# First attention's last tile: operands of the subtraction and multiplication, order of the exponentials, place of residual and weight pieces

### What is the reference?

```python
def _L0_xattn_ref(query, key, value, Wq, bq, Wk, bk, Wv, bv, Wo, bo):
    B, S, D, H = (2, 1024, 512, 16)
    DK = D // H
    q = (query @ Wq + bq).reshape(Bq, Sq, H, DK)
    k = (key @ Wk + bk).reshape(Bq, Sk, H, DK)
    v = (value @ Wv + bv).reshape(Bq, Sk, H, DK)
    scores = jnp.einsum('bqhd,bkhd->hbqk', q, k) / np.sqrt(DK)
    attn = jax.nn.softmax(scores.reshape(H * Bq, Sq, Sk), axis=0).reshape(H, Bq, Sq, Sk)
    out = jnp.einsum('hbqk,bkhd->bqhd', attn, v).reshape(Bq, Sq, H * DK)
    return out @ Wo + bo
...
x = x + _L0_xattn_ref(_layernorm(x), ctx_1024, ctx_1024, ...)
x = x + _L0_attn_ref(_layernorm(x), ...)
x = x + _L0_ffn_ref(_layernorm(x), ...)
```

### What was edited?

In the last tile VectorE subtracts `m_all` (SBUF) from pieces 0, 1, 2 singly and 3 and 4 together, GpSimd pieces 5, 6, 7 singly. The exponentials go in the order 0, 5, 1, 2, 6, 3, 7, 4, and the sums follow it. The reciprocal goes to `r_last`, a part of `extra` in SBUF, and is not copied to PSUM; both engines multiply by it, and it no longer waits for GpSimd's multiplications of tile 14. GpSimd does the low part of the first chunk of the output weight ahead of tile 14's multiplications, VectorE the other three after the last multiplication. The residual products of rows 3 and 1 go before and after the first attention products, `keep_warm` is gone, and `out_first` comes one group later.

```diff
--- before.py
+++ after.py
@@ -128,6 +128,9 @@
         POOL_PIECES = 6
         AHEAD = 4
         SUMMED = 3
+        LAST_EXP = (0, 5, 1, 2, 6, 3, 7, 4)
+        DVE_SUBTRACTS = ((0, 1), (1, 1), (2, 1), (3, 2))
+        r_last = extra[:, 1536:1536 + P]
 
         def raw_of(t):
             return raw_odd if t % 2 else raw[:]
@@ -239,7 +242,7 @@
         def probs_t(u):
             return blocks[:, u * B:(u + 1) * B]
 
-        names = """x_in_0 x_in_1 x_in_2 x_in_3 wq_in wk_in wv_in cols_in bv_in bo_in tab_in ctx_in_0 ctx_in_1 ctx_hi ctx_lo wq_split xq_split wkv_hi wkv_lo wraw_in wodd_in wsplit_hi wsplit_lo wo_lo wq2_lo
+        names = """x_in_0 x_in_1 x_in_2 x_in_3 wq_in wk_in wv_in cols_in bv_in bo_in tab_in ctx_in_0 ctx_in_1 ctx_hi ctx_lo wq_split xq_split wkv_hi wkv_lo wraw_in wodd_in wsplit_hi wsplit_lo wo_hi wo_lo wq2_lo
             tab_mul ones_done pos_psum pos_done x_hi_done x_lo_done small_in
             ident_done stats_done mv_done eps_done std_done rstd_done ln_done tr_done q_psum qadd_done qblk_done xb_done
             kv_psum kv_evac v_ready s_psum s_evac max_done m_steps m_done sub_dve sub_pool exp_done
@@ -418,7 +421,7 @@
                     pe.wait_ge(s["xb_done"], 1)
                     pe.wait_ge(s["kv_evac"], 8 * T)
                 elif b == 1:
-                    pe.wait_ge(s["attn_dve"], T + 2)
+                    pe.wait_ge(s["r_done"], 2 * (T - 1) + 1)
                 mm(ps[:, OUT_BANKS[b], :], ident[:], x_res[:, b, :], start=True, stop=False, skip_group_check=True)
 
             def out_term(b, c, u, v, last):
@@ -552,7 +555,7 @@
             def head_sums(n):
 
                 for p in range(n):
-                    pe.wait_ge(s["exp_done"], 8 * (T - 1) + p + 1)
+                    pe.wait_ge(s["exp_done"], 8 * (T - 1) + LAST_EXP.index(p) + 1)
                     for u in range(2):
                         last = mm(ps[:, 1, :], ident[:], piece(T - 1, p)[:, 0, u * D:(u + 1) * D], start=p + u == 0,
                                   stop=p == n - 1 and u == 1, skip_group_check=True)
@@ -677,14 +680,14 @@
             residual_in(0)
             residual_in(2)
             pe.wait_ge(s["sum_done"], 3 * T + 1)
-            keep_warm(1, 4)
+            residual_in(3)
             attend(T - 1, 0)
-            residual_in(3)
+            residual_in(1)
+            attend(T - 1, 1)
             out_first()
-            for w in range(1, C):
-                attend(T - 1, w)
+            attend(T - 1, 2)
+            attend(T - 1, 3)
             out_rest(0)
-            residual_in(1)
             for b in range(1, B):
                 out_rest(b)
             for b in range(B):
@@ -1077,6 +1080,14 @@
                 if t >= 2:
                     act.wait_ge(s["acc_done"], 2 * (t - 2) + w // 2 + 1)
                 copy((late if t > 0 else acc)[:, w // 2, :], ps[:, av_bank(t, w), :]).then_inc(s["late_evac"], 1)
+
+            def last_exp(p):
+
+                if p < 5:
+                    act.wait_ge(s["sub_dve"], 3 * (T - 1) + min(p, 3) + 1)
+                else:
+                    act.wait_ge(s["sub_pool"], T - 1 + p - 4)
+                nc.scalar.activation(piece(T - 1, p), piece(T - 1, p), ACT.Exp).then_inc(s["exp_done"], 1)
 
             def exp(t, p):
 
@@ -1182,15 +1193,18 @@
                 if more:
                     ctx_split(t + 1, 3)
                 else:
-                    weight_hi(0)
+                    act.wait_ge(s["wraw_in"], 16)
+                    act.wait_ge(s[WEIGHTS[0][1]], WEIGHTS[0][2])
+                    copy(w_hi[:, 0, 0], raw[:, 0]).then_inc(s["wo_hi"], 1)
+                    copy(w_hi[:, 0, 1:C], raw[:, 1:C]).then_inc(s["wsplit_hi"], 1)
                 v_copy(t, 0)
                 if not more:
                     late_copy(t - 2, 3)
                 s_copy(t, 3)
             v_copy(T - 1, 1)
             v_copy(T - 1, 2)
-            for p in range(8):
-                exp(T - 1, p)
+            for p in LAST_EXP:
+                last_exp(p)
             v_copy(T - 1, 3)
 
             def split_hi(k, b):
@@ -1394,11 +1408,6 @@
                 pool.wait_ge(s["wsplit_hi"], n + 1)
                 pool.tensor_tensor(w_lo[:, n % 2], weight_raw(n), w_hi[:, n % 2], ALU.subtract).then_inc(s["wsplit_lo"], 1)
 
-            def out_weight_lo(c):
-                pool.wait_ge(s["wsplit_hi"], 1)
-                done = pool.tensor_tensor(w_lo[:, 0, c], raw[:, c], w_hi[:, 0, c], ALU.subtract)
-                done.then_inc(s["wo_lo"], 1)
-
             def spread(t, n):
                 return t[:, :].rearrange("p (o q u) -> p o q u", o=1, u=1).broadcast_to([P, n, P, 2])
 
@@ -1410,11 +1419,18 @@
                 part = pairs(t, 6, 2)
                 pool.tensor_tensor(part, part, spread(m_all, 8), ALU.subtract).then_inc(s["sub_pool"], 1)
 
+            def last_subtract():
+                pool.wait_ge(s["m_done"], 2 * (T - 1) + 1)
+                for p in (5, 6, 7):
+                    part = pairs(T - 1, p, 1)
+                    pool.tensor_tensor(part, part, spread(m_all, 4), ALU.subtract).then_inc(s["sub_pool"], 1)
+
             def normalise(t, first=8 - POOL_PIECES, end=8):
                 pool.wait_ge(s["r_done"], 2 * t + 1)
                 for p in range(first, end):
                     part = pairs(t, p, 1)
-                    pool.tensor_tensor(part, part, spread(r_all, 4), ALU.mult).then_inc(s["attn_pool"], 1)
+                    pool.tensor_tensor(part, part, spread(r_all if t < T - 1 else r_last, 4),
+                                       ALU.mult).then_inc(s["attn_pool"], 1)
 
             def late_add(t, w):
                 pool.wait_ge(s["late_evac"], 2 * t + w // 2 + 1)
@@ -1433,27 +1449,29 @@
                 if 1 <= t < T - 1:
                     normalise(t - 1)
                 elif t == T - 1:
+                    pool.wait_ge(s["wo_hi"], 1)
+                    pool.tensor_tensor(w_lo[:, 0, 0], raw[:, 0], w_hi[:, 0, 0], ALU.subtract).then_inc(s["wo_lo"], 1)
                     normalise(t - 1, end=4)
+                    late_add(t - 2, 3)
+                    normalise(t - 1, first=4, end=5)
                 if 2 <= t < T - 1:
                     late_add(t - 1, 1)
-                subtract(t)
-                if t == T - 1:
-                    normalise(t - 1, first=4)
+                if t < T - 1:
+                    subtract(t)
+                else:
+                    last_subtract()
+                    normalise(t - 1, first=5)
                 for b in range(2):
                     if t + 2 < T:
                         ctx_split(t + 2, b)
                 for b in range(B):
                     v_bias(t, b)
-                if 2 <= t < T - 1:
+                if 2 <= t < T - 2:
                     late_add(t - 1, 3)
                 for b in range(2, B):
                     if t + 2 < T:
                         ctx_split(t + 2, b)
-            out_weight_lo(0)
             normalise(T - 1, first=6)
-            out_weight_lo(1)
-            out_weight_lo(2)
-            out_weight_lo(3)
 
             weight_lo(1)
             pool.wait_ge(s["wraw_in"], 16 * 2)
@@ -1587,7 +1605,15 @@
                 if t > 0:
                     dve.wait_ge(s["sub_pool"], t)
                 tt(m_all[:], m_ps, m_next[:, 1, :], ALU.max).then_inc(s["m_done"], 1)
-                tt(m_ps, m_ps, m_next[:, 1, :], ALU.max).then_inc(s["m_done"], 1)
+                if t < T - 1:
+                    tt(m_ps, m_ps, m_next[:, 1, :], ALU.max).then_inc(s["m_done"], 1)
+
+            def last_subtract():
+                dve.wait_ge(s["m_done"], 2 * (T - 1) + 1)
+                m_last = m_all[:, :].rearrange("p (o q u) -> p o q u", o=1, u=1)
+                for p, n in DVE_SUBTRACTS:
+                    part = pairs(T - 1, p, n)
+                    tt(part, part, m_last.broadcast_to([P, 4 * n, P, 2]), ALU.subtract).then_inc(s["sub_dve"], 1)
 
             def subtract(t):
                 dve.wait_ge(s["m_done"], 2 * t + 2)
@@ -1596,8 +1622,12 @@
                     tt(part, part, m_wide.broadcast_to([P, 8, P, 2]), ALU.subtract).then_inc(s["sub_dve"], 1)
 
             def total(t, k):
-                p, n = (((0, 4) if t < T - 1 else (SUMMED, 4 - SUMMED)), (4, 2), (6, 2))[k]
-                dve.wait_ge(s["exp_done"], 8 * t + p + n)
+                if t < T - 1:
+                    p, n = ((0, 4), (4, 2), (6, 2))[k]
+                    dve.wait_ge(s["exp_done"], 8 * t + p + n)
+                else:
+                    p, n = ((5, 1), (6, 2), (3, 2))[k]
+                    dve.wait_ge(s["exp_done"], 8 * t + max(LAST_EXP.index(p), LAST_EXP.index(p + n - 1)) + 1)
                 if k == 0 and t > 0:
                     dve.wait_ge(s["attn_dve"], t)
                 nc.vector.tensor_reduce(r_ps if k == 0 else z_next[:, k % 2, :], over_pairs(t, p, n), AX.XY,
@@ -1632,16 +1662,19 @@
                 dve.wait_ge(s["z_steps"], 2 * t + 2)
```

(36 more changed lines are left out.)

### What did one profiled run look like?

One profiled execution on the slowest core, in us unless ns is written; L12 is line 12 of the kernel. 1 busy time (PEld: TensorE's weight loads), 2 busy tenths in 40 slices (PEclk: granted clock), 3 DMA queues, 4 the chain that ended last, 5 costly groups with the idle time before them and its releaser, 6 DMA issues.

```text
span 715.2 us, 17800 instructions
## 1 busy us (share of the span) xinstructions
PE 700.5 (98%) x7769; PEld 560.0 (78%) x7769; DVE 628.7 (88%) x515; ACT 487.2 (68%) x696; POOL 506.8 (71%) x285
## 2 busy tenths in 40 slices
PE   8999999999999999999999999999999999999988
PEld 7787887888888888888888888888667667878776
DVE  6888999999999999999999999999996467977795
ACT  5578768686776867777686777768653446735682
POOL 2663989999999999999999999996894020054400
PEclk9999999999999999999999999999999999999999
DMA  8411010101101010110101011010003799621101
GB/s 329 149 50 38 22 61 2 60 2 60 60 2 60 2 60 1 60 60 2 61 1 61 6 55 60 1 60 1 2 1 119 237 363 372 246 105 60 60 1 60
DMA packets 15934, 53.93 MB, mean 75 GB/s; under 512 B 1905, under 2 KB 2417, under 8 KB 12529
## 3 DMA queue, kind: packets, MB, share of 16 engines
q1 hardware_dynamic: 15856, 52.80, 20.7%
HBM read 42.38 MB, written 10.42 MB: 74 GB/s over the span
## 4 chain that ended last, share of the span: by engine, by line
PE 76%; DVE 15%; ACT 4%; issue 3%; DMA 2%; POOL 0%; SPq 0%; DVEq 0%; POOLq 0%; ACTq 0%
PE ps L478 20%; PE ps L501 19%; PE ps L522 8%; PE ps L545 7%; PE ps L400 3%; DVE extra L1574 3%; DVE extra L1603 2%; DVE s_buf L1596 2%; DVE ps L1603 2%; PE ps L599 2%; PE ps L456 2%; PE ps L411 2%; PE ps L879 2%; PE ps L392 2%; PE ps L748 1%
## 5 line engine op out<-in xcount | busy, mean ns | idle before, releaser
L1417 POOL TENSOR_TENSOR s_buf<-s_buf,r_all 128x1024 f32<-128x1024 f32 x92 | 195.1, 2159 | 2.4 <-DVE r_all L1616 2.4
L1071 ACT COPY s_buf<-ps 128x1024 f32<-128x1024 f32 x128 | 123.2, 1015 | 31.2 <-PE ps L522 31.2
L1087 ACT ACTIVATE s_buf<-s_buf 128x1024 f32<-128x1024 f32 x128 | 133.8, 1063 | 7.8 <-DVE s_buf L1596 7.8
L1574 DVE TENSOR_REDUCE extra<-s_buf 128x128 f32<-128x2048 f32 x48 | 109.3, 2277 | 4.6 <-ACT s_buf L1071 4.6
L1596 DVE TENSOR_TENSOR s_buf<-s_buf,ps 128x2048 f32<-128x2048 f32 x48 | 106.9, 2283 | 0.5
L1384 POOL TENSOR_TENSOR v_buf<-v_buf,extra 128x512 f32<-128x512 f32 x64 | 80.9, 1296 | 7.9 <-ACT v_buf L1063 7.9
L1603 DVE TENSOR_REDUCE ps<-s_buf 128x128 f32<-128x4096 f32 (+1 forms) x16 | 67.6, 4227 | 15.3 <-ACT s_buf L1087 15.3
L1063 ACT COPY v_buf<-ps 128x512 f32<-128x512 f32 x64 | 37.6, 587 | 63.9 <-PE ps L501 63.1
L522 PEld LDWEIGHTS ps<-q_t,k_t 32*128 32x128 f32 x2048 | 63.0, 186 | 18.7 <-issue 17.3
L522 PE MATMUL ps<-q_t,k_t 32*128 32x128 f32 x2048 | 75.1, 283 | 0.2
L1603 DVE TENSOR_REDUCE extra<-s_buf 128x128 f32<-128x2048 f32 x32 | 72.9, 2277 | 0.9 <-ACT s_buf L1087 0.9
(11 more groups left out here) (275 smaller groups left out, 1483.0 us busy)
## 6 DMA issues: line engine op xcount, KB each, us to landing
rel_scratch<-blocks SPq DMA_DIRECT2D x32, 286.0 KB, 7.8
extra<-in_ctxT SPq DMA_DIRECT2D x8, 1024.0 KB, 4.9
s_buf<-rel_scratch SPq DMA_DIRECT2D x7, 1114.0 KB, 9.3
raw<-in_ctxT SPq DMA_DIRECT2D x7, 1024.0 KB, 4.9
s_buf<-in_Wv SPq DMA_DIRECT2D x2, 1024.0 KB, 9.9
raw<-in_Wq SPq DMA_DIRECT2D x2, 1024.0 KB, 7.1
extra<-in_EvRel SPq DMA_DIRECT2D x1, 2048.0 KB, 11.9
extra<-rel_scratch SPq DMA_DIRECT2D x1, 1114.0 KB, 8.5
```

The source lines that it names most:

```text
L1071: copy(piece(t, 2 * w + u).rearrange("p e (u n) -> p (e u) n", u=2), ps[:, 2 * u:2 * u + 2, :]).then_inc(s["s_evac"], 1)
L1087: nc.scalar.activation(piece(t, p), piece(t, p), ACT.Exp).then_inc(s["exp_done"], 1)
L1417: pool.tensor_tensor(part, part, spread(r_all, 4), ALU.mult).then_inc(s["attn_pool"], 1)
L1574: nc.vector.tensor_reduce(m_ps if k == 0 else m_next[:, k % 2, :], over_pairs(t, 2 * k, 2), AX.XY, ALU.max).then_inc(s["max_done"], 1)
```

### How long did it take before?

| what | before |
| --- | --- |
| median of the runs | 717.1 us |
| span of the profiled execution | 715.2 us |
| busy: TensorE / VectorE / ScalarE / GpSimd | 98% / 88% / 68% / 71% |
| last tile's maximum ready (VectorE, `m_all`) | 509.57 us |
| last tile's exponentials end (ScalarE) | 520.43 us |
| last tile's reciprocal ready (VectorE, `r_all`) | 525.6 us |
| first multiplied pieces attended (TensorE, L545) | from 528.37 us |
| rest of the output projection, first rows (TensorE, L425) | from 534.8 us to 537.5 us |

### Did it help?

Change in run time: +2.2%.

The changed kernel takes 732.07 us (median of four, 731.7 to 733.2) against 716.7 us before: the ratio is 1.0219, 95% interval 1.0206 to 1.0232, so it is slower by 15.4 us. The profiled execution has a span of 730.6 us against 715.2.

What follows compares the result with a forecast made beforehand. Where the change acts, VectorE was taken to bound the kernel, with TensorE waiting. About 14 us lost less 1 given back made 13 us, taken as 12.5: 729.6 us, range 721 to 735.

Steps and rivals of the forecast that it cites:

- The premise: Kernel's first 20 us: VectorE and GpSimd operations on SBUF do not overlap; a VectorE piece takes 0.65 us alone, 2.88 beside GpSimd.
- Step 1, the subtraction: Last tile: VectorE's five pieces alternate with GpSimd's three, ending near 522 us instead of 516.5; reciprocal near 531 instead of 525.6.
- Step 2, GpSimd's queue: Tile 14's three multiplications left on GpSimd and its four bias additions end near 534 us instead of 527.
- Step 3, the multiplications: Last tile: VectorE's three multiplications, in turns with GpSimd's, end near 542.5 us instead of 532.6.
- Step 4, the low pieces: Output weight's three low pieces on VectorE, with GpSimd's 4.59 us subtraction getting a turn between them, end near 550 to 551.
- Step 5, the output products: First output rows' products, at 534.9 to 537.5 us before, end about 14 us later.
- What was given back: Savings set against the loss: the moved residual product, 0.9 us, and the reciprocal's copy, 0.3 us.
- The way to the other side: Both engines overlap as before, exponentials end 0.7 us earlier, copy and residual product saved: 716.0 us; chance of faster 0.05.

### Why was the prediction right?

**The cause.** The change made VectorE's subtractions and multiplications of the last tile read both inputs from SBUF (the maximum and the reciprocal had come from PSUM), and put a third such step, three low pieces of the output weight, on VectorE, all while GpSimd works on SBUF. The two engines then take turns, instruction by instruction, and the last tile's results come late. Shown by undoing it: with the maximum read from PSUM again the kernel took 727.9 us instead of 732.1; with the reciprocal from PSUM as well, and one residual product back in its old place, 720.8; and with GpSimd's next weight subtraction held until the low pieces were done 717.3, which is the time before. The orders of pieces and exponentials stayed as changed in all three, so together they cost nothing that shows. Shown from the other side too: the kernel before with nothing changed but the maximum's place for VectorE took 725.0 us.

**The premise, from the kernel's first 20 us.** The prediction took from a VectorE subtraction of 128x512, 0.65 us alone and 2.88 beside a GpSimd one of 2.71, that two such instructions exclude each other. That held. The Trainium skill says in "SBUF — State Buffer", section "Who interferes with whom", that a VectorE instruction with two SBUF inputs contends with a GpSimd instruction that reads SBUF. The section "Summary: rules for kernel authors" of the same page of the Trainium skill adds that the one that issues second blocks until the first is done. The traces agree: four subtractions took 11.55 us with both inputs in SBUF and 5.68 with one in PSUM, beside the same three GpSimd pieces. The section "Who interferes with whom" of the Trainium skill also says that a VectorE instruction with at most one SBUF input, outside the two-port modes, does not contend. By that, the PSUM copies should free both engines, and they did: 6.68 us for three multiplications, as before the change.

**Step 1, the subtraction** was to end near 522 us instead of 516.5, with five pieces and GpSimd's three in turns. It ended at 521.35. The reciprocal was to come near 531; it came at 530.43.

**Step 2, GpSimd's queue.** Its leftover multiplications and bias additions were to end near 534; they ended at 534.5, and TensorE waited 3.0 us for them. The four additions took 7.01 us instead of 4.98, as one of VectorE's multiplications got a turn among them.

**Step 3, the multiplications** were to end near 542.5; they ended at 540.80, 1.7 us earlier. They took 10.34 us for 6.68 of own work. Singly they took 2.94, 3.35 and 4.21 us, where 2.2 to 2.3 is their own: the first two met only short bias additions (1.25 us each), and the third met a multiplication of 2.1.

**Step 4, the low pieces.** The three low pieces of the output weight were to be cut by GpSimd's 4.59 us subtraction and end near 550 to 551. The terms named give less: 542.5, 1.9 for the pieces and 4.59 make 549.0. They took 8.17 us instead of the 1.89 that they need when GpSimd waits, and ended at 548.89. They met two GpSimd instructions, not one: the first piece lost 2.0 us to GpSimd's second multiplication, the second 4.3 to the subtraction. The end was near because this turn, which no term named, made up for multiplications that had ended 1.7 us sooner than forecast; that is luck.

**Step 5, the output products, was mis-sized.** The first rows' products were to end about 14 us later, which is as much later as the low pieces (536.4 before, 550 to 551 forecast). In the trace the low pieces ended 12.5 us later and the products 16.7: at about 554.2 instead of 537.5. So the time from the last low piece to the end of these products grew from 1.1 to 5.3 us, which the prediction left as it was. Two things made it grow. One is the queue: before, GpSimd made the low pieces while VectorE made `odd_lo` (the low part of the attention's result, which these products need), and TensorE was well into the products when the last low piece came. After, `odd_lo` stood behind the low pieces on VectorE, and all ten products behind it. Before, then after:

```profile
532.54 0.68 DVE L1674 TENSOR_TENSOR odd_lo<-ps,odd_hi 128x512 fp32r<-128x512 f32 x1
532.56 3.82 POOL L1399 TENSOR_TENSOR w_lo<-raw,w_hi 128x512 fp32r<-128x512 f32 x3
...
535.11 0.39 PE L425 MATMUL ps<-w_hi,odd_hi 128*128 128x512 f32 x1
535.35 0.39 PE L425 MATMUL ps<-w_lo,odd_hi 128*128 128x512 f32 x1
```

```profile
548.82 2.47 DVE L1714 TENSOR_TENSOR odd_lo<-ps,odd_hi 128x512 fp32r<-128x512 f32 x4
...
550.14 0.63 PE L428 MATMUL ps<-w_hi,odd_hi 128*128 128x512 f32 x1
550.57 0.63 PE L428 MATMUL ps<-w_lo,odd_hi 128*128 128x512 f32 x1
```

The other is the pace, half of what it was. Windows show it (from and to, length, busy and instructions of TensorE, weight load, VectorE, ScalarE, GpSimd, granted clock, DMA), after and then before:

```profile
544.10:549.50 5.40, 0.03 (x4) 0.00 (x0) 5.40 (x4) 1.87 (x2) 3.64 (x1) 0.82 0.00 0
549.50:554.00 4.50, 4.45 (x11) 3.49 (x12) 1.79 (x3) 0.00 (x0) 0.00 (x0) 0.50 0.85 322
```

```profile
534.80:537.50 2.70, 2.70 (x15) 2.07 (x12) 1.23 (x3) 1.87 (x2) 2.70 (x3) 1.00 0.18 27
```

TensorE was idle for 5.4 us, and then its granted clock was 0.50, the level of 1.2 GHz, where it was 1.00 before. Ten products 0.43 us apart instead of 0.23 are 2.0 us; the other 2.2 of the 4.2 us are the queue. The kernel whose turns were all removed has the same queue at the full clock, and there this stretch took 3.4 us (534.4 to 537.7), between the 1.1 before and the 5.3 after. The prediction had the late start and neither of these two.

**What was given back.** The moved residual product was to save 0.9 us and saved about 0.7: from the statistics of the first rows to those of the second there are 2.92 us instead of 3.63. The copy of the reciprocal was to save 0.3, and did: the multiplications start 0.03 us after the reciprocal is ready instead of 0.36. A further 0.6 us came back behind the change: the transposes start 16.0 us later and the end is 15.4 later. The two traces lie 16.0 us apart up to the second attention's middle (596 us before) and 15.4 from 613 us on, so it came back there; why is open.

**The sum.** 13 us by the terms (14 less 0.9 and 0.3 is 12.8), 12.5 taken, 15.4 measured. The turns' path was right, and its size up to the last low piece 1.6 us too large (12.5 us instead of 14.1). The stretch behind it was 4.2 us too small, 2.0 of them the clock. These two errors went opposite ways, so that the forecast missed the time by less than the second of them is luck. The way to the other side, both engines overlapping and 716.0 us, needed what the first 20 us of the trace already spoke against. It also counted on exponentials that end 0.7 us earlier. With the maximum read from PSUM again they ended 1.0 us earlier, and the reciprocal was ready no sooner (525.56 against 525.58 us), since VectorE's second sum could start no sooner (518.55 against 518.57). With the turns gone, the rest of the change was worth nothing that shows (717.33 against 717.3 us). That kernel also had the residual product and the reciprocal's copy back as they were, so what those two alone are worth without the turns was not tried.

### What carries over to other kernels?

Before work is given to VectorE and GpSimd at once, look where each VectorE instruction reads its second input: from PSUM the two engines run side by side, from SBUF they run one after the other, and a copy of 0.3 us into PSUM can save several. The trace shows such turns as instructions that are too long and not as idle time, so compare the time of one instruction with that of its twin elsewhere. When a long GpSimd instruction off the critical path stands beside short VectorE ones on it, hold it back until they are done. When work moves to another engine, ask what stands behind it in that engine's queue: here a result that TensorE needed. And where TensorE will sit idle longer than before, add the slower products behind the gap, here 2 us behind 5.4 us.

### What did the runs show of the hardware?

- The engines alternated: when both had a next instruction ready, the one that had waited got the turn. Single VectorE pieces of 1.1 us took 3.17 us, and single GpSimd pieces of 2.1 took 3.1 to 3.2. Four VectorE pieces (5.68 us of own work) and three GpSimd pieces (6.39) took 11.55 us together, and each of two VectorE instructions of 2.2 us got in between GpSimd multiplications of 2.1.
- So one short instruction can wait for a whole long one: three pieces of 0.63 us took 5.32 us beside a GpSimd subtraction of 4.60.
- A VectorE instruction with one input in PSUM and a GpSimd instruction on SBUF kept their own lengths side by side: 5.68 and 6.39 us, where both inputs in SBUF gave 11.55 and 9.36.
- Idle gaps of TensorE of 3.25 and 5.4 us were followed by a granted clock of 0.64 (over 3.7 us) and 0.50 (over 4.5 us); products that come 0.23 us apart came 0.43 apart. Behind the gap of 3.25 us the clock was still 0.96 for the first 1.1 us and then 0.58 over 4.0 us.
